# The last batch's scans cut into two halves of its tokens, and the instruction orders of all engines redrawn

## What was changed

For the last batch (b = 7) a unit is two states over one half of the tokens: `unit(b, k)` gives channel half, first state and token half. Units 0 to 15 are the first 256 tokens, 16 to 31 the last. Each unit has two exponentials and two scans of 256 elements where it had one of 512; after a unit of the first half VectorE copies the last column of both states into `carry`, from which the scans of the second half start. Gating, transposes and the copy of y^T now run for token half 7 after unit 15 and for token half 8 after unit 31. The lists of the opening and of the closing are new on all five engines; those of iterations 1 to 4 are the same.

```diff
+        carry = sb("carry", [P, NH, NS])
...
         def gated(i, h):
-            return NH * i + h + 1 if i < NB else NH * NB + 1
+            return NH * i + h + 1
...
+        def unit(b, k):
+            return (k // NS, k % NS, 0) if b < NB - 1 else (k // 8 % 2, 2 * (k % 8), k // 16)
+        def units_until(i, h):
+            return UNITS * i + NS * (h + 1) if i < NB - 1 else UNITS * (NB - 1) + NS * (i - NB + 1) + NS // 2 * (h + 1)
...
 # GpSimd, bu
+                if b < NB - 1:
+                    G.tensor_tensor(at, u[:, h].unsqueeze(1).broadcast_to([P, 2, L]), b_all[:, s:s + 2],
+                                    ALU.mult).then_inc(bu_ready, 1)
+                else:
+                    G.tensor_tensor(at.rearrange("p u (s l) -> p (u s) l", s=2),
+                                    u[:, h, half_tokens(t)].unsqueeze(1).broadcast_to([P, 4, L // 2]),
+                                    b_all[:, s:s + 4, half_tokens(t)], ALU.mult).then_inc(bu_ready, 1)
...
 # ScalarE, discount
+                    for j in range(2):
+                        last = A.activation(states(s_ps[:, n % BANKS])[:, j], dt[:, h, half_tokens(t)], ACT.Exp,
+                                            scale=a_neg[:, h, s + j:s + j + 1])
+                    last.then_inc(dA_ready, 1)
...
 # VectorE, scan
+                h, s, t = unit(b, k)
+                if t == 1:
+                    dve.wait_ge(carried, k - NS + 1)
+                for j in range(2):
+                    last = V.tensor_tensor_scan(states(h_of)[:, j], states(s_ps[:, n % BANKS])[:, j], states(hb[:, n % SLOTS])[:, j],
+                                                carry[:, h, s + j:s + j + 1] if t else 0.0, ALU.mult, ALU.add)
+                last.then_inc(scan_done, 1)
+                if t == 0:
+                    dve.wait_ge(scan_done, n + 1)
+                    V.tensor_reduce(carry[:, h, s:s + 2], states(h_of)[:, :, L // 2 - 1:L // 2], AX.X, ALU.add).then_inc(carried, 1)
...
 # TensorE, sum_unit
+                for m in range(NQ):
+                    q, end = (m, k % NS == NS - 1) if b < NB - 1 else (NQ // 2 * (k // NS) + m % 2, k % 8 == 7 and m >= 2)
+                    last = T.matmul(y_ps[:, q], hb[:, n % SLOTS, P * m:P * m + P], ident[:],
+                                    start=False, stop=end, is_transpose=True, skip_group_check=True)
...
 # VectorE's opening
-                stats_x(0); weave_taps(); round_gate(); skip_diagonals(); stats_x(1); round_up()
-                rest_of_gate(); make_u(0, 0); rest_of_up(); scan(0, 0); times_c(0, 0); scan(0, 1); scan(0, 2)
+                stats_x(0); weave_taps(); round_gate(); rest_of_gate(); skip_diagonals(); stats_x(1)
+                round_up(); rest_of_up(); make_u(0, 0); stats_x(2); scan(0, 0); times_c(0, 0); scan(0, 1)
...
 # ScalarE's opening
-                normalize_x(0); take_xnT(0); decay_rates(); silu_conv(0, 0); silu_conv(0, 1); silu_z(0, 0)
-                take_xproj(0); silu_z(0, 1); step_size(0, 0); normalize_x(1); step_size(0, 1); discount(0, 0)
+                normalize_x(0); take_xnT(0); silu_conv(0, 0); silu_conv(0, 1); silu_z(0, 0); take_xproj(0)
+                normalize_x(1); silu_z(0, 1); step_size(0, 0); decay_rates(); discount(0, 0); take_xnT(1)
+                discount(0, 1); step_size(0, 1); discount(0, 2); discount(0, 3); discount(0, 4)
...
 # VectorE's closing, from unit 27 of the last batch
-                times_up(6, 6); times_c(7, 27); scan(7, 28); scan(7, 29); times_up(6, 7); times_c(7, 28)
-                scan(7, 30); times_up(6, 8); times_c(7, 30); scan(7, 31); times_up(6, 9); times_c(7, 31)
-                gate_y(7, 1); times_up(6, 10); gate_y(8, 1); times_up(6, 11); stats_o(7); times_up(6, 12)
-                times_up(6, 13); add_x(7); stats_x1(7); stats_f(6); split_tokens(7); times_up(7, 0)
+                times_c(7, 26); times_up(6, 6); times_up(6, 7); stats_o(7); times_c(7, 27); times_up(6, 8)
+                scan(7, 28); times_up(6, 9); gate_y(8, 0); times_c(7, 28); times_up(6, 10); scan(7, 29)
+                add_x(7); times_up(6, 11); stats_x1(7); scan(7, 30); scan(7, 31); times_up(6, 12)
+                times_c(7, 30); times_up(6, 13); times_c(7, 31); split_tokens(7); router_max(7); stats_f(6)
+                times_up(7, 0); times_up(7, 1); router_weights(7); times_up(7, 2); times_up(7, 3)
+                gate_y(8, 1); add_x1(6); times_up(7, 4); times_up(7, 5); stats_o(8); times_up(7, 6)
```

More of the change, by code:

```diff
@@ L157, in home @@
         def home(stage, i, h=None):
-            if i == NB:
+            if i == NB and (stage, h) != ("yT", 0):
                 return second_half[stage]
@@ L423, in opening @@
[L423 to L427, removed]
@@ new lines, in opening @@
+                times_c(2, 5); weigh(0, 7); bu(2, 7); weigh(0, 8); times_c(2, 9); bu(2, 8); scales_x1(1)
+                weigh(0, 9); times_c(2, 13); bu(2, 9); weigh(0, 10); weigh(0, 11); weigh(0, 12); bu(2, 10)
+                weigh(0, 13); times_c(2, 17); bu(2, 11); scales_f(0); bu(2, 12); times_c(2, 21); bu(2, 13)
+                times_c(2, 23); make_u(3, 0); bu(2, 14); times_c(2, 25); bu(2, 15); weigh(1, 3); weigh(1, 4)
+                bu(3, 0); times_c(2, 29); bu(3, 1); weigh(1, 5); bu(3, 2)
@@ new lines, in opening @@
+                silu_conv(1, 1); discount(0, 9); discount(0, 10); discount(0, 11); discount(0, 12)
+                take_xproj(1); discount(0, 13); discount(0, 14); discount(0, 15); discount(0, 16)
+                normalize_x(2); discount(0, 17); discount(0, 18); discount(0, 19); step_size(1, 0)
+                discount(0, 20); discount(0, 21); discount(0, 22); discount(0, 23); silu_z(1, 0)
+                discount(0, 24); discount(0, 25); discount(0, 26); discount(0, 27); take_yT(0, 0)
+                discount(0, 28); discount(0, 29); discount(0, 30); discount(0, 31); step_size(1, 1)
@@ new lines, in opening @@
+                discount(1, 0); take_xnT(2); discount(1, 1); discount(1, 2); discount(1, 3); silu_z(1, 1)
+                take_yT(0, 1); discount(1, 4); discount(1, 5); normalize_o(0); discount(1, 6); discount(1, 7)
+                discount(1, 8); discount(1, 9); silu_conv(2, 0); discount(1, 10); discount(1, 11)
+                discount(1, 12); normalize_x1(0); discount(1, 13); take_x1T(0); discount(1, 14)
+                discount(1, 15); discount(1, 16); silu_conv(2, 1); silu_tile(0, 0); discount(1, 17)
@@ new lines, in opening @@
+                take_xproj(2); discount(1, 18); discount(1, 19); discount(1, 20); router_exp(0)
+                silu_tile(0, 1); silu_tile(0, 2); step_size(2, 0); discount(1, 21); discount(1, 22)
+                discount(1, 23); discount(1, 24); take_yT(1, 0); silu_tile(0, 3); discount(1, 25)
+                discount(1, 26); take_w_feat(0); discount(1, 27); discount(1, 28); silu_tile(0, 4)
+                silu_z(2, 0); discount(1, 29); discount(1, 30); discount(1, 31); discount(2, 0)
+                step_size(2, 1); discount(2, 1); discount(2, 2); discount(2, 3); discount(2, 4)
@@ new lines, in opening @@
+                silu_tile(0, 12); discount(2, 17); discount(2, 18); silu_tile(0, 13); discount(2, 19)
+                take_x1T(1); discount(2, 20); discount(2, 21); take_xproj(3); discount(2, 22); silu_tile(1, 0)
+                discount(2, 23); discount(2, 24); router_exp(1); silu_tile(1, 1); silu_tile(1, 2)
+                normalize_f(0); silu_tile(1, 3); step_size(3, 0); discount(2, 25); discount(2, 26)
+                take_w_feat(1); discount(2, 27); discount(2, 28); silu_tile(1, 4); silu_z(3, 0)
@@ L669, in iteration @@
+                silu_tile(1, 5); discount(2, 29); discount(2, 30); discount(2, 31); discount(3, 0)
+                silu_tile(1, 6); step_size(3, 1); load_softplus(); discount(3, 1); take_yT(2, 0)
+                discount(3, 2); discount(3, 3); discount(3, 4); silu_tile(1, 7); take_yT(2, 1)
+                silu_tile(1, 8); silu_z(3, 1); discount(3, 5); discount(3, 6); discount(3, 7); discount(3, 8)
+                silu_tile(1, 9)
             def iteration(i):
@@ new lines, in closing @@
+                discount(7, 20); discount(7, 21); silu_tile(6, 1); silu_tile(6, 2); discount(7, 22)
+                discount(7, 23); router_exp(6); discount(7, 24); discount(7, 25); silu_tile(6, 3)
+                take_w_feat(6); silu_tile(6, 4); take_yT(7, 1); silu_tile(6, 5); discount(7, 26)
+                discount(7, 27); silu_tile(6, 6); silu_tile(6, 7); silu_tile(6, 8); discount(7, 28)
+                discount(7, 29); silu_tile(6, 9); normalize_o(7); silu_tile(6, 10); silu_tile(6, 11)
@@ new lines, in closing @@
+                discount(7, 30); discount(7, 31); silu_tile(6, 12); normalize_x1(7); silu_tile(6, 13)
+                take_x1T(7); silu_tile(7, 0); silu_tile(7, 1); router_exp(7); silu_tile(7, 2); normalize_f(6)
+                silu_tile(7, 3); take_yT(8, 0); silu_tile(7, 4); take_w_feat(7); take_yT(8, 1)
```

(122 more changed lines are left out.)

314 lines of the change are left out of this document (108 added, 206 removed).

## The program it belongs to

```python
# Mamba block, d_inner 256, 16 states, xc = silu(conv(x @ W_in))
dt = softplus(dt_r @ W_dt + b_dt); A = -exp(A_log)
def step(h, inp):                       # over the 512 tokens of a batch
    dA = exp(dt_i[..., None] * A)
    h = dA * h + dt_i[..., None] * B_i[:, None, :] * x_i[..., None]
    y = einsum('bds,bs->bd', h, C_i)
...
y = (y + xc * D) * silu(z) @ W_out
x = x + layernorm(y)
# experts: 8 of width 176, two of them weighted per token, and a shared one of width 352
hg = einsum('th,ehi->eti', xf, wg); hu = einsum('th,ehi->eti', xf, wu)
eo = einsum('eti,eih->eth', silu(hg) * hu, wd)
y = einsum('te,eth->th', wdense, eo) + (silu(xf @ swg) * (xf @ swu)) @ swd
x = x + layernorm(y)
```

## Where the time went without the edit

| | before |
|---|---|
| time, median of 3 runs | 641.98 us (641.18 to 642.09) |
| the profiled execution, time / span | 642.78 us / 641.0 us |
| VectorE busy | 581.5 us (91%) |
| TensorE matmuls busy | 578.5 us (90%) |
| GpSimd busy | 561.4 us (88%) |
| ScalarE busy | 516.8 us (81%), of which table loads 174.5 us (136 of 1283 ns) |
| scans | 256 of 128x512, about 1.2 us each |

### Its profile

How to read it: one execution, slowest core, us unless ns; L and a number is a source line. 1 busy time by engine, 2 the same in 40 slices (tenths; PEclk the granted TensorE clock), 3 DMA queues, 4 the chain that set the end, 5 groups by cost and what they waited for, 6 DMA issues and landing times. The chain is left out here.

```text
span 641.0 us, 10666 instructions
## 1 busy us (share of the span) xinstructions
PE 578.5 (90%) x3570; PEld 463.0 (72%) x3570; DVE 581.5 (91%) x1087; ACT 516.8 (81%) x765; POOL 561.4 (88%) x393
## 2 busy tenths in 40 slices
PE   7694777899998999999999999999999988899896
PEld 5263664677776886787777786888678777788795
DVE  4799999999999999999999999999999999985543
ACT  4684788698998999889988999889989887874552
POOL 1499979899899999999999999999999999975444
PEclk9799898799999999999999999999999989999899
DMA  8691740345005810284025700392006700100000
GB/s 227 252 373 66 304 157 17 136 196 198 1 18 161 336 67 2 86 311 182 2 84 179 301 17 2 120 359 100 2 0 236 327 1 2 33 2 1 18 2 16
DMA packets 28438, 78.41 MB, mean 122 GB/s; under 512 B 4160, under 2 KB 19680, under 8 KB 20192
## 3 DMA queue, kind: packets, MB, share of 16 engines
q1 hardware_dynamic: 28384, 77.74, 32.8%
HBM read 75.11 MB, written 2.62 MB: 121 GB/s over the span
## 5 line engine op out<-in xcount | busy, mean ns | idle before, releaser
L401 POOL TENSOR_TENSOR hb<-u,b_all 128x1024 f32<-128x1024 f32 x128 | 304.7, 2388 | 15.8 <-PE y_ps L1171 8.8
L844 DVE TENSOR_TENSOR_SCAN s_ps<-s_ps,hb 128x512 f32<-128x512 f32 x184 | 221.5, 1218 | 6.3 <-ACT s_ps L572 3.5
L572 ACT ACTIVATE s_ps<-dt,a_neg 128x512 f32<-128x512 f32 x256 | 169.1, 685 | 33.7 <-DVE hb L851 23.4
L506 ACT ACT_TABLE_LOAD x136 | 174.5, 1283 | 3.1 <-PEq L1449 0.7
L1171 PE MATMUL y_ps<-ident,hb 128*128 128x128 f32 x1024 | 145.0, 277 | 10.5 <-DVE hb L851 8.1
L1171 PEld LDWEIGHTS y_ps<-ident,hb 128*128 128x128 f32 x1024 | 121.1, 143 | 32.0 <-DVE hb L851 10.8
L415 POOL TENSOR_TENSOR act<-act,w_feat 128x512 f32<-128x512 f32 (+1 forms) x99 | 114.7, 1161 | 21.8 <-DVE act L923 16.5
L851 DVE TENSOR_TENSOR hb<-s_ps,c_all 128x512 f32<-128x512 f32 x184 | 122.5, 677 | 1.0 <-DVE s_ps L844 0.5
L625 ACT ACTIVATE silu_g<-g_ps 128x512 f32<-128x512 f32 (+3 forms) x126 | 69.1, 549 | 53.8 <-PE g_ps L1216 51.1
L923 DVE TENSOR_TENSOR act<-silu_g,u_ps 128x512 f32<-128x512 f32 (+3 forms) x126 | 77.9, 618 | 23.3 <-PE u_ps L1216 16.4
L408 POOL TENSOR_TENSOR hb<-hb,c_all 128x512 f32<-128x512 f32 x72 | 92.2, 1283 | 0.7 <-DVE hb L844 0.7
(11 more groups left out here) (165 smaller groups left out, 820.4 us busy)
## 6 DMA issues: line engine op xcount, KB each, us to landing
b_all<-bc_dram SPq DMA_DIRECT2D x32, 1024.0 KB, 7.7
c_all<-bc_dram SPq DMA_DIRECT2D x32, 1024.0 KB, 5.8
xln<-in_L_attn_x_dram SPq DMA_DIRECT2D x8, 256.0 KB, 2.8
x<-in_L_attn_x_dram SPq DMA_DIRECT2D x8, 256.0 KB, 2.8
out_dram<-y_out SPq DMA_DIRECT2D x7, 256.0 KB, 5.7
c_all<-in_L_ffn_wg_dram SPq DMA_DIRECT2D x1, 704.0 KB, 6.4
c_all<-in_L_ffn_wu_dram SPq DMA_DIRECT2D x1, 704.0 KB, 4.7
w_down<-in_L_ffn_wd_dram SPq DMA_DIRECT2D x1, 704.0 KB, 13.4
```

The lines of the kernel that those rows point to most:

```text
L401: G.tensor_tensor(hb[:, n % SLOTS:n % SLOTS + 2], u[:, h].unsqueeze(1).broadcast_to([P, 2, L]), b_all[:, s:s + 2], ALU.mult).then_inc(bu_r ...
L506: A.preload_act_table_set(name)
L572: A.activation(s_ps[:, n % BANKS], dt[:, h], ACT.Exp, scale=a_neg[:, h, s:s + 1]).then_inc(dA_ready, 1)
L844: V.tensor_tensor_scan(h_of, s_ps[:, n % BANKS], hb[:, n % SLOTS], 0.0, ALU.mult, ALU.add).then_inc(scan_done, 1)
```

## Expected

The prediction took VectorE as full in the middle and closing. From 642 us it took 3 for the opening and 2 for the closing (10 less 6 less 2), giving 637.0 us, range 632.5 to 642.5.

## Measured

About level: a run takes 0.32% more time than it did.

The change made the kernel slower: 643.55 us (median of 20 runs, 641.42 to 646.45) beside 641.38 us for the kernel before (20 runs, 640.21 to 643.59), a ratio of 1.0032, 95% interval 1.0019 to 1.0045, or about 2 us (0.3%). The profiled execution took 643.82 us with a span of 642.0 us. That is close to its median, while the profiled execution of before (642.78 us) was 1.4 us over its own, so the two traces show less of the difference than the medians do.

What follows compares the result with a forecast made beforehand.

Steps and rivals of the forecast that it cites:

- 10 less 2: Closing: 10 us of waits hidden, less about 2 us of leftover sums moved into the tail, before the split's cost.
- what the opening changes is kept through the middle: Iterations 1 to 4: VectorE is busy 69.35 us of 70, so its opening savings last, if GpSimd follows.
- VectorE sets the pace until the last scans: Middle and closing: VectorE is full, 69.35 us of 70 and later 29.24 of 30, so its time counts.
- the split costs about 6 us of VectorE: Last batch's scans: 0.1 us for each of 32 extra starts, 0.2 us for each of 16 carries.
- 10 us of waits between the last scan and half 7's experts can be hidden: Closing: of 16.5 us with VectorE and TensorE waiting for each other, 10 us go by readying half 7 earlier.
- about 2 us of sums would be left over for the tail: Closing: TensorE, busy 25.75 us of 30, can take little more, so about 2 us of sums move to the end.
- the opening would save 3 us: Opening: filling VectorE's idle gaps of 3.42 and 2.26 us and getting the first hb earlier saves 3 us.
- The way to slower that I named: Carries and halved scans cost 10 us, half 8's sums stall the tail, table switches eat the opening's gain; slower had chance 0.16.

## Looking back

### Why the prediction was wrong

I forecast 637 us and a gain of 5; the kernel became about 2 us slower. The main cause is a price on the engine that is full: cutting the last batch's 32 scans into 64 pieces with 16 carries adds 6.7 us of VectorE and about 4.7 us to the time, and the order that it makes possible gives back only about 3.3. With the pieces and the carry taken out under the same lists (the split for free) the kernel took 638.97 us; with the pieces put into the old lists it took 648.02 us instead of 641.27. Against the forecast, the new order gave 3.3 us where I had 8 (10 less 2), the opening cost 1.0 where I had a gain of 3, and the price was 4.7 where I had 6: two terms fell short by 4.7 and 4.0 us, and one was forecast 1.3 too high.

- **That what the opening changes is kept through the middle: right.** The first scan of batch 4 is 0.59 us later after the change, and the gating of batch 6's first channel half, where the closing begins, is 0.59 us later too.
- **That VectorE sets the pace until the last scans: right in the old order, in part in the new one.** The pieces put into the old lists cost 6.6 us of time for 6.7 us of VectorE. With whole scans under the new lists VectorE is idle 4.3 us of the 60 from 510 to 570 us.
- **That the split costs about 6 us of VectorE: right in size, wrong in its parts.** A whole scan takes 1.13 us from its start to the next instruction's, two pieces 1.17, two pieces with a carry behind them 1.38, two that start from a carry 1.30. I had put 0.1 us on each extra start and 0.2 on each carry; it is 0.04 and 0.21, and 0.13 more for a unit that starts from the carry, which I had not counted. With the carry alone taken out the kernel took 641.16 us. I put nothing on the 32 extra exponentials, and that held: with whole exponentials under the pieces the kernel took 644.43 us, no less than 643.55. The trace of the pieces without a carry shows 0.04 us per extra instruction. The Trainium skill, "Vector Engine (DVE) Microarchitecture Reference", section 5.2 (Measured stream behaviour on trn2), gives a fixed cost of about 75 ns per instruction after queue overlap; the measured one is less than that.
- **That 10 us of waits between the last scan and half 7's experts can be hidden: this is the step that failed first.** I took the 16.5 us from the last scan (577.13 us) to half 7's first expert product (593.58 us) as time in which both engines wait. VectorE did, for 6.5 us of it, but TensorE was working on batch 6's expert tiles: it was busy 15.36 us of these 16.45, idle 1.1. There were no 10 us to hide. After the change half 7 is gated 28.5 us earlier, at 551.97 us, and its first product still starts at 593.81: batch 6's tiles stand in front of it on a busy TensorE, and the VectorE call that writes the tokens it reads (`split_tokens`) stands behind the last scans and runs at 593.25. Even with the split for free the product came only 4.1 us sooner (587.83 us in a trace whose closing began 1.66 us earlier), and 3.7 of the 4.1 are TensorE work that the new order moves behind the product; TensorE's waits in front of it shrank by 0.4 us, from 9.65 to 9.25.
- **That about 2 us of sums would be left over for the tail: right as work, about 1.0 as time.** Behind half 7's first product TensorE is busy 39.7 us before and 41.7 with the split for free; from that product to the end it is 47.4 us and 48.4.
- **That the opening would save 3 us: this step failed too.** The gaps before the first scan were filled and it started at 30.07 us, not 31.36, but VectorE then waited for exponentials (1.44 us at 40.41 us), and batch 0's first channel half was gated at 67.57 us, not 65.36. An earlier first scan did not carry. With the new opening alone the kernel took 642.22 us beside 641.27, ratio 1.0001 to 1.0029.
- **The way to slower that I named (644.5 us) came near by its time, not by its parts:** I had halved scans and carries at 10 us of VectorE, where they took 6.7, and a tail stalled by half 8's sums, where the tail grew by 0.8 us, from 47.4 to 48.2. That the opening gains nothing was right; three more table loads are there, but no run shows that they are the reason. I had given this way a small chance because of the 10 us.

The account: opening 1.0 slower, new order with a free split 3.3 faster, price of the split 4.7, together 2.4 us slower, where 2 was measured. These are three steps of one path from the kernel before to the kernel after, so they must add up but for rounding and scatter, and their sum proves nothing more. From the intervals of its two ratios I estimate 3.4 to 6.0 us for the price. The traces, from the gating of batch 6's first channel half to the end, give 3.5 for the price and 3.1 for the order.

What stays open is the exact size of the closing's part. From that gating, whose lists up to there differ only in the opening, to the end, the two traces give 158.8 and 159.2 us, 0.4 more; the timed runs with the new closing alone give 2.5 us more, 1.6 to 3.5, and their trace 159.6 us, 0.8 more. One trace each is not a median, and the traced execution of before was 1.4 us over its own. What made the opening slower by its 1.0 us was not isolated either: the trace of the new opening alone reaches that gating at 481.78 us, 0.42 earlier than the kernel before, so the loss of the medians does not stand in it.

### What to carry to other kernels

A gap on one engine is worth what the engine that sets the pace in that stretch loses in it. Before pricing a chain as hidden time, look at what the busiest engine does meanwhile: here VectorE waited, but TensorE was busy 15.36 us of 16.45. And cutting work into pieces on an engine that is full has to be paid before any overlap comes: price each extra piece by the start-to-start time, the wait for its own result included.

### What the runs showed of the hardware

A carry costs more than its work. The copy of two columns starts 1.30 us after the pair of scans that it waits for, where without it the next instruction started after 1.17 us; the wait alone is 0.13 us, the copy 0.08 from its start to the next. A scan piece that starts from a value in memory lasts 0.73 us by the median, one that starts from zero 0.68.

A pause of TensorE costs a second time, in its clock. After the change TensorE waited 4.22 us for an expert product of VectorE's that stood behind scans in the new list. TensorE's timeline of the kernel after, and the table by stage:

```profile
554.33 0.50 PE L1266 MATMUL u_ps<-x1T_lo,s_up_hi 128*128 128x512 f32 x1 [4.22 <-DVE act L973]
554.67 0.40 PE L1267 MATMUL u_ps<-x1T_hi,s_up_lo 128*128 128x512 f32 x1
...
555.51 0.63 PE L1267 MATMUL g_ps<-x1T_hi,s_gate_lo 128*96 128x512 f32 x1
```

```profile
550.00:555.00 5.00, 0.78 (x5) 0.56 (x4) 4.90 (x9) 4.19 (x8) 5.00 (x4) 1.00 0.00 0
555.00:560.00 5.00, 5.00 (x25) 4.38 (x24) 4.81 (x8) 3.36 (x6) 3.49 (x2) 0.66 0.36 104
```

It was busy 0.78 us of five; in the next five the granted clock was 0.66 of full speed on average, between the levels of 1.2 and 2.4 GHz, and matmuls of 512 columns took 0.63 us where they take 0.40. That agrees with the Trainium skill, "TensorE: Matmul & The Clock Gate", section "What's actually happening": the throttled state is the default, and activity releases it. Such pauses are not what makes the closing slower: over the three stages from 510 to 600 us the granted clock is 0.94, 1.00, 0.94 before and 0.94, 0.94, 1.00 after.

Runs of one kernel differ with that clock. The kernel after took 641.42 us with a mean granted clock of 0.979 and 646.45 us with 0.963. Much of the spread arises in the opening: the five traces with the new opening reach the gating of batch 6's first channel half between 479.80 and 484.33 us, the three with the old one between 482.20 and 483.08. In the same five traces the granted clock from 60 to 130 us falls as that time grows: 0.97 (479.80), 0.94 (480.54), 0.88 (481.78 and 482.79), 0.85 (484.33). Which of the two drives the other no run here separates. A difference of 1 us between two traces of this kernel therefore says little until they are aligned at such a landmark, behind the opening.
